# First layer: the decay scan over tokens made by a matrix product in the loop instead of scans behind it

## Time and profile before

| | before |
|---|---|
| median of 3 runs | 1755.48 us (1755.27 to 1757.34) |
| profiled execution, its own time | 1756.96 us |
| its span, slowest core (core 5) | 1755.2 us |
| spans of the 8 cores | 1747.2 to 1755.2 us |
| PE / DVE / ACT / POOL busy over the span | 91% / 50% / 42% / 14% |
| granted clock, core 5 | 0.958 |

### The profile page before, as it was taken

How to read it: one execution, slowest core, us unless ns; L and a number is a source line. 1 busy time by engine, 2 the same in 40 slices (tenths; PEclk the granted TensorE clock), 3 DMA queues, 4 the chain that set the end, 5 groups by cost and what they waited for, 6 DMA issues and landing times.

```text
span 1755.2 us, 24528 instructions; the slowest of 8 cores (1747.2 to 1755.2 us)
## 1 busy us (share of the span) xinstructions
PE 1589.3 (91%) x8656; PEld 776.0 (44%) x8656; DVE 879.6 (50%) x1627; ACT 730.8 (42%) x1116; POOL 244.9 (14%) x214
## 2 busy tenths in 40 slices
PE   3788888954999998999998999999999999699997
PEld 1344444422644444445554544444444444544443
DVE  4788988787112226756443523742224566421122
ACT  5799999268331124443323312421111224614210
POOL 3223333561010014000000000000010000200002
PEclk7899999975999999999999999999999999699999
DMA  9877767574565758920101011473375001595346
GB/s 276 226 254 259 250 232 227 119 131 150 107 109 94 131 126 180 248 41 1 49 1 36 13 49 48 77 128 50 58 121 109 26 26 38 133 229 97 60 85 96
DMA packets 71686, 205.77 MB, mean 117 GB/s; under 512 B 4304, under 2 KB 6432, under 8 KB 71568
## 3 DMA queue, kind: packets, MB, share of 16 engines
q0 software_dynamic: 40464, 93.84, 31.1%
q1 hardware_dynamic: 31104, 110.38, 18.5%
HBM read 229.10 MB, written 33.82 MB: 150 GB/s over the span
## 4 chain that ended last, share of the span: by engine, by line
PE 73%; ACT 11%; DMA 5%; DVE 4%; issue 3%; POOL 2%; ACTq 1%; DVEq 1%; SPq 0%; POOLq 0%
PE v_h1ps L1252 13%; PE v_h2ps L1269 12%; PE mlp_a L2102 6%; PE mlp_a L2119 6%; ACT scr_s L515 6%; ACT scr_s L508 4%; PE mlp_a L2134 3%; PE ab_bank L1802 3%; PE ab_bank L1795 3%; PE ab_bank L1749 3%; PE ab_bank L1738 3%; PE mlp_r L2134 3%; PE ab_bank L1872 2%; PE ab_bank L1850 2%; DMA wq<-aWq 2%
## 5 line engine op out<-in xcount | busy, mean ns | idle before, releaser
L1252 PE MATMUL v_h1ps<-m_sel_fm,m_w 128*128 128x512 bf16 (+1 forms) x1152 | 229.4, 361 | 1.9 <-DVE m_sel_fm L1106 1.9
L1269 PE MATMUL v_h2ps<-m_w,m_h1q 128*128 128x512 bf16 x1024 | 222.8, 379 | 0.0
L1167 ACT ACTIVATE m_h1q<-v_h1ps,fb_s 128x512 bf16<-128x512 f32 (+1 forms) x144 | 92.2, 641 | 296.3 <-PE v_h1ps L1252 296.2
L1124 DVE SCALAR_TENSOR_TENSOR m_acc<-v_h2ps,w_sel,m_acc 128x512 f32<-128x512 f32 x96 | 72.0, 751 | 245.7 <-PE v_h2ps L1269 217.0
L568 PE MATMUL yps<-ring,wsum 128*32 128x512 f32 (+1 forms) x512 | 149.1, 616 | 25.7 <-POOL wsum L449 25.7
L1252 PEld LDWEIGHTS v_h1ps<-m_sel_fm,m_w 128*128 128x128 bf16 x1152 | 114.1, 100 | 112.6 <-issue 2.4
L652 DVE SCALAR_TENSOR_TENSOR scr_v<-ring,wvs_bc 128x1024 bf16<-128x1024 f32 x128 | 157.2, 1255 | 8.7 <-DMA ring<-x_all 5.9
L1269 PEld LDWEIGHTS v_h2ps<-m_w,m_h1q 128*128 128x128 bf16 x1024 | 100.3, 98 | 120.2
L2070 ACT ACTIVATE gate_prod<-mlp_a 128x512 bf16<-128x512 f32 x64 | 38.2, 597 | 256.8 <-PE mlp_a L2102 256.6
L515 ACT ACTIVATE scr_s<-ring,a_mv 128x1024 bf16<-128x1024 f32 x112 | 127.4, 1139 | 2.4
L508 ACT ACTIVATE scr_s<-ring 128x1024 bf16<-128x1024 f32 x112 | 117.1, 1046 | 17.1 <-DMA ring<-x_all 12.9
(11 more groups left out here) (337 smaller groups left out, 2281.5 us busy)
## 6 DMA issues: line engine op xcount, KB each, us to landing
ring<-x_all SPq DMA_DIRECT2D x64, 1024.0 KB, 10.2
m_w<-fW POOLq DMA_DIRECT2D x15, 2048.0 KB, 15.3
sel_dram<-m_xn SPq DMA_DIRECT2D x32, 264.0 KB, 2.1
y_dram<-x_tok SPq DMA_DIRECT2D x4, 2048.0 KB, 23.0
x_tok<-y_dram SPq DMA_DIRECT2D x16, 512.0 KB, 4.4
x_tok<-y_dram POOLq DMA_DIRECT2D x16, 512.0 KB, 6.1
out<-x_tok SPq DMA_DIRECT2D x4, 2048.0 KB, 29.8
x_tok<-x_all POOLq DMA_DIRECT2D x14, 512.0 KB, 6.1
```

Source lines behind the costliest of these rows:

```text
L1167: s.activation(out=h1q[:, ft * D + r0:ft * D + r0 + w], in_=h1ps[n % 4][:, 0:w], func=AF.Gelu_apprx_tanh, bias=fb1_s[:, q * 8 + ft:q * 8 + ...
L1252: ii = t.matmul(h1ps[n % 4][:, 0:w], lhsT=w1[:, dt * D + ft * P:dt * D + (ft + 1) * P], rhs=sel_fm[:, dt * D + r0:dt * D + r0 + w], start= ...
L1269: ii = t.matmul(h2ps[m % 4][:, :], lhsT=h1q[:, ff * D + rt * P:ff * D + (rt + 1) * P], rhs=w2[:, ff * D + h * 512:ff * D + (h + 1) * 512], ...
```

The diff, cut to its core (semaphore counts and the loading lines on the host left out):

```diff
+def build_scan_consts():
+    t = np.arange(P)
+    lag = t[None, :] - t[:, None]
+    m = np.where(lag >= 0, GAMMA ** np.maximum(lag, 0), 0.0)
+    first = m.copy()
+    first[0, :] = 0.0
+    first[1, 0] = 1.0
+    return {'scan_m': m.astype(np.float32), 'scan_first': first.astype(np.float32),
+            'scan_pow': np.tile(GAMMA ** (t + 1.0), (P, 1)).astype(np.float32)}
...
-        s_fm = at_kib('s_fm', (P, 2 * T), F32, 32)
-        decay = at_kib('decay', (P, T), F32, 100)
...
-        y16 = at_kib('y16', (P, D), BF16, 120)
...
+        scan_m, scan_first, scan_pow = (x_tok[:, (NT - 1) * D + k * P:(NT - 1) * D + (k + 1) * P] for k in range(3))
+        y_tail = y_fm.bitcast(F32)[:, :].rearrange('p (dt t) -> p dt t', dt=ND)[:, :, T // 2 - P:T // 2]
+        y_last = at_kib('y_last', (P, D), F32, 72)[:, :].rearrange('p (dt t) -> p dt t', dt=ND)
+        carry = [yag[:, 8 * k:8 * k + 8] for k in (1, 2)]
         es_ps = ExitStack()
-        yps = [es_ps.enter_context(nc.psum_tensor(f'yps{i}', [P, D], F32)) for i in range(2)]
+        yps = es_ps.enter_context(nc.psum_tensor('yps', [P, D], F32))
+        turn = es_ps.enter_context(nc.psum_tensor('own_turn', [P, D], BF16))
+        mps_sum = es_ps.enter_context(nc.psum_tensor('mean_sum', [P, 512], F32))
         qps = es_ps.enter_context(nc.psum_tensor('qps', [P, D], F32))
-        turn = es_ps.enter_context(nc.psum_tensor('turn', [P, D], BF16))
-        mps_sum = es_ps.enter_context(nc.psum_tensor('mean_sum', [P, 512], F32))
+        ysc = es_ps.enter_context(nc.psum_tensor('ysc', [P, D], F32))
...
+        def y32_of(tt):
+            return y_last if tt == NT - 1 else y_tail
         def x_tile(n):
...
         def tile_of(gi, j):
             return 4 * gi + j
+        def act_done(gi):
+            return 14 * (gi // 2) + (8, 14)[gi % 2]
...
         def lanes_of(gi, j):
...
+            g.dma_start(out=scan_m, in_=cD['scan_m']).then_inc(sem('ld_c'), 16)
+            g.dma_start(out=scan_first, in_=cD['scan_first']).then_inc(sem('ld_c'), 16)
+            g.dma_start(out=scan_pow, in_=cD['scan_pow']).then_inc(sem('ld_c'), 16)
...
-            def state_product(c, side):
-                tt = c + side * (NT // 2)
-                sc = s_fm[:, (c % 2) * T:(c % 2 + 1) * T]
-                g.tensor_tensor(out=x_tok[:, tt * D:(tt + 1) * D], in0=x_tok[:, tt * D:(tt + 1) * D],
-                                in1=sc[:, side::2], op=ALU.mult).then_inc(sem('a_prod'), 1)
             def add_x(i):
...
-            for c in range(ND - 1):
-                g.wait_ge(sem('a_scan'), at('a_scan', 2 * c + 2))
-                for side in range(2):
-                    if c + side >= 2:
-                        g.wait_ge(sem('a_dots'), at('a_dots', 2 * (c - 1) + side))
-                    state_product(c, side)
-                    add_x(2 * c + side)
+            for i in range(2 * (ND - 1)):
+                add_x(i)
...
             def stats(gi, between=None):
                 js = [j for j in range(4) if j not in bn_tiles(gi)]
-                s.drain()
+                k0 = act_done(gi) - 2 * len(js)
+                def next_slot(k):
+                    if k >= 3:
+                        s.wait_ge(sem('a_act'), at('a_act', k - 2))
+                    return scr_s[:, k % 4 * D:(k % 4 + 1) * D]
...
-                    s.activation(out=scr_s[:, q * D:(q + 1) * D], in_=x_tile(n), func=AF.Identity, scale=-1.0 / D,
-                                 accum_out=mv[:, 2 * n:2 * n + 1])
+                    s.activation(out=next_slot(k0 + q), in_=x_tile(n), func=AF.Identity, scale=-1.0 / D,
+                                 accum_out=mv[:, 2 * n:2 * n + 1]).then_inc(sem('a_act'), 1)
...
-                s.drain()
...
-                    ii = s.activation(out=scr_s[:, q * D:(q + 1) * D], in_=x_tile(n), func=AF.Square,
-                                      bias=mv[:, 2 * n:2 * n + 1], accum_out=mv[:, 2 * n + 1:2 * n + 2])
-                ii.then_inc(sem('a_stat'), 1)
+                    s.activation(out=next_slot(k0 + len(js) + q), in_=x_tile(n), func=AF.Square,
+                                 bias=mv[:, 2 * n:2 * n + 1], accum_out=mv[:, 2 * n + 1:2 * n + 2]).then_inc(sem('a_act'), 1)
...
             def q_evict(tt):
...
+            s.drain()
...
+            s.wait_ge(sem('a_yev'), at('a_yev', NT))
...
             def y_rows(gi):
                 tt, g = gi // 2, gi % 2
-                if g == 0 and tt >= 2:
-                    t.wait_ge(sem('a_ysum'), at('a_ysum', tt - 1))
+                if g == 0 and tt >= 1:
+                    t.wait_ge(sem('a_ysum'), at('a_ysum', tt))
...
-                        t.matmul(yps[tt % 2][lanes_of(gi, j), h * 512:(h + 1) * 512], lhsT=wsum_of(gi, j),
+                        t.matmul(yps[lanes_of(gi, j), h * 512:(h + 1) * 512], lhsT=wsum_of(gi, j),
...
             def own_transpose(tt):
...
-                    t.wait_ge(sem('a_yev'), at('a_yev', tt))
+                    t.wait_ge(sem('a_ownev'), at('a_ownev', tt))
...
-            def y_transpose(tt):
+            def y_scan(tt):
                 t.wait_ge(sem('a_ysum'), at('a_ysum', tt + 1))
-                t.wait_ge(sem('a_ownev'), at('a_ownev', tt + 1))
+                if tt >= 1:
+                    t.wait_ge(sem('a_yev'), at('a_yev', tt))
+                m = scan_first if tt == 0 else scan_m
                 for dt in range(ND):
-                    ii = t.transpose(out=turn[:, dt * P:(dt + 1) * P], in_=y16[:, dt * P:(dt + 1) * P],
-                                     identity=cS['ident16'][:, :])
+                    ii = t.matmul(ysc[:, dt * P:(dt + 1) * P], lhsT=y32_of(tt)[:, dt, :], rhs=m, start=True, stop=True)
...
-                y_transpose(tt - 1)
+                y_scan(tt - 1)
...
             def coefs(gi):
                 c0 = 4 * gi
-                v.wait_ge(sem('a_stat'), at('a_stat', gi + 1))
+                v.wait_ge(sem('a_act'), at('a_act', act_done(gi)))
...
-                v.tensor_scalar(out=y16[:, :], in0=yps[tt % 2][:, :], scalar1=mps_sum[:, tt % 2:tt % 2 + 1], scalar2=None,
+                v.tensor_scalar(out=y32_of(tt), in0=yps[:, :].rearrange('p (dt t) -> p dt t', dt=ND), scalar1=mps_sum[:, tt % 2:tt % 2 + 1], scalar2=None,
...
             def y_evict(tt):
                 v.wait_ge(sem('a_ytr'), at('a_ytr', tt + 1))
-                try3 = turn[:, :].rearrange('p (dt t) -> p dt t', dt=ND)
+                ysc3 = ysc[:, :].rearrange('p (dt t) -> p dt t', dt=ND)
                 if tt == 0:
-                    v.tensor_copy(y_fm3[:, :, 0:1], try3[:, :, 1:2])
-                    v.tensor_copy(y_fm3[:, :, 1:P], try3[:, :, 1:P]).then_inc(sem('a_yev'), 1)
+                    v.tensor_copy(carry[0], ysc3[:, :, P - 1])
+                    v.tensor_copy(y_fm3[:, :, 0:P], ysc3).then_inc(sem('a_yev'), 1)
                 else:
-                    v.tensor_copy(y_fm3[:, :, tt * P:(tt + 1) * P], try3).then_inc(sem('a_yev'), 1)
+                    old, new = carry[(tt - 1) % 2], carry[tt % 2]
+                    v.scalar_tensor_tensor(out=new, in0=old, scalar=GAMMA ** P, in1=ysc3[:, :, P - 1], op0=ALU.mult, op1=ALU.add)
+                    for dt in range(ND):
+                        ii = v.scalar_tensor_tensor(out=y_fm[:, dt * T + tt * P:dt * T + (tt + 1) * P], in0=scan_pow,
+                                                    scalar=old[:, dt:dt + 1], in1=ysc[:, dt * P:(dt + 1) * P], op0=ALU.mult, op1=ALU.add)
+                    ii.then_inc(sem('a_yev'), 1)
...
-            v.memset(decay[:, 0:2], 0.0)
-            v.memset(decay[:, 2:HT + 2], GAMMA)
-            v.drain()
             def router_dot(i):
...
-            for c in range(ND):
-                sc = s_fm[:, (c % 2) * T:(c % 2 + 1) * T]
+            def state_product(c, side, lo, hi):
+                tt = c + side * (NT // 2)
+                return v.tensor_tensor(out=x_tok[:, tt * D + lo:tt * D + hi], in0=x_tok[:, tt * D + lo:tt * D + hi],
+                                       in1=mps[c % 2][:, 2 * lo + side:2 * hi:2], op=ALU.mult)
+            v.wait_ge(sem('v0_ldr'), at('v0_ldr', 16))
+            center_router(v, r_bcs[0])
+            v.wait_ge(sem('a_qev'), at('a_qev', NT))
+            for c in range(ND - 1):
+                v.wait_ge(sem('a_mmm'), at('a_mmm', 2 * c + 2))
+                for side in range(2):
+                    state_product(c, side, 0, D).then_inc(sem('a_prod'), 1)
                 if c >= 2:
-                    v.wait_ge(sem('a_prod'), at('a_prod', 2 * (c - 1)))
-                for half in range(2):
-                    v.wait_ge(sem('a_mmm'), at('a_mmm', 2 * c + half + 1))
-                    v.tensor_tensor_scan(out=sc[:, half * HT:(half + 1) * HT], data0=decay[:, 2 * half:2 * half + HT],
-                                         data1=mps[c % 2][:, half * HT:(half + 1) * HT],
-                                         initial=sc[:, HT - 1:HT] if half == 1 else 0.0,
```

(45 more changed lines are left out.)

## The result

| | before | after |
|---|---|---|
| median | 1755.38 us | 1771.95 us |
| ratio to before, 95% interval | | 1.0089 (1.0078 to 1.0101) |
| span, slowest core | 1755.2 us (core 5) | 1771.0 us (core 1) |
| POOL busy over the span | 14% | 12% |

The account below looks back on a forecast made before the run. VectorE was taken to bound the loop once ScalarE's drains went, and TensorE the part behind it. The loop's +14 us and -9 us behind it gave +5 us, 1760.5 us, range 1751 to 1768 us.

Parts of the forecast that it names:

- -9 us for what follows it: Behind the loop: -2 us from TensorE, -8 us from the tail, about 1 us added by the last block's f32 products.
- The price of the operations: VectorE in the loop: eight 128x128 operations 0.26 us apart, 2.1 us, plus about 0.15 us for the carry.
- The growth of a pass: Loop: VectorE's pass grows by 1.65 us, less 0.65 us of slack, so a pass gets 1.0 us longer.
- I take +14 us: Loop: 15 passes give 15 us, of which the first passes, paced by DMA, may swallow 1 or 2.
- The forecast's 1 us for them: Last block, ahead of the tail: its f32 products on TensorE add about 1 us.
- The part behind the loop: After the loop: TensorE bounds with 256 products in 57.9 us; the sum there is -9 us.
- 2 us of TensorE's waits: Behind the loop: without waits TensorE's 256 products take about 56 us instead of 57.9, counted as -2 us.
- 8 us of the tail behind its last product: From TensorE's end to the last statistic: 17.5 us shrink to about 10 with no scan or full product left, -8 us.

## Why the time went up, and why the forecast was too low

The forecast was 1760.5 us, slower by 5, in a range up to 1768. The measured 1771.95 us is 16.6 us slower: the direction held, the size and the range did not. The forecast was the sum of +14 us for the loop and -9 us for what follows it up to the last statistic. Measured were +20.1 and -6.1 us, and 2.6 us more that it had no term for, most of it in the second FFN.

**The main cause** is VectorE's work in the loop. Bringing y to y_fm took one copy of 0.60 us a pass; with the carry it takes nine small operations, 2.15 us. VectorE was already nearly full (it waited 0.65 us of a 16.97 us pass), so the pass grew to 18.01 us. With the nine operations put back to one copy (which leaves the carry out), and all else of the change kept, the kernel took 1756.34 us, 15.6 us less, at 17.00 us a pass.

**The price of the operations: right.** The forecast took them from sixteen operations of the same shape elsewhere, 0.26 us apart, and had 2.25 us with the carry; measured were 2.15. The Trainium skill's "Perfetto Trace Analysis", section "Optimizing Scalar/DVE Operations", gives VectorE about 125 ns of access overhead for each instruction on PSUM; this trace agrees: 1.01 us more for nine instructions than for one over the same 1024 columns (2.15 against 1.14) are 126 ns for each of the eight extra ones. The second operand doesn't explain them: two products of 1024 columns each with one operand in PSUM and one outside it took 2.27 us in the same kernel, 1.14 each, as the plain copy did.

**The growth of a pass: close, in part by luck.** The forecast said 1.0 us, as 1.65 of new work less 0.65 of slack; an undisturbed pass grew by 1.04, as 1.55 less 0.51. Both terms were too large, by 0.10 and 0.14, and the errors nearly cancel. The forecast took the whole wait of 0.65 us for slack; with only the drains taken off the old kernel the pass fell from 16.97 to 16.46 us, so 0.51 was slack. That kernel took 1750.04 us, 5.0 us less. In the changed kernel the same removal is worth nothing: with the drains put back the pass stayed at 18.01 us and the time at 1770.00 us.

**The step that failed is the size of the loop's term, "I take +14 us"**: 15 passes of 1.0 us, less 1 or 2 that the first passes, paced by DMA, would swallow. Nothing was swallowed, and two terms were missing; up to the last addition to y the loop lost 20.1 us. By the medians of the cores:

- 13.8 us in the third to the fourteenth pass, 1.15 each. Most of the 0.11 above the undisturbed pass are three passes of 18.3 to 18.4 us. Passes with 0.35 us more were there before too (17.33 us), but the next one made it up (16.61 us); in the changed kernel none does. What makes these passes longer was not looked for.
- 2.1 us in the first two passes, where the forecast counted 2 us and took 1 or 2 off. The first grew by 0.3 us, the second by 1.9: before the change the second took 16.47 us, the length of a pass without the drains, so it had no slack to give.
- 1.4 us in the last pass, which VectorE doesn't pace: it was 12.5 us and is 13.9, and 13.8 with the nine operations put back to one. The size points to TensorE's f32 products (2.02 us where the transpositions took 0.61), which no run took out. The forecast's 1 us for them was laid on the last block alone, but at the end of the loop they seem to lie on the path twice, here and between the last addition to y and the first product of m (3.6 us before, 4.9 after, on every core): 2.7 us.
- 2.7 us ahead of the first addition to y, where the forecast had nothing. The three new constants are a part of it: they arrive among the first loads, and the last piece of Wv is added 2.0 us later (21.9 to 23.9 us). With them loaded behind Wq that was 22.4 us, but only 0.6 us of it was left at the end of the loop, and the kernel's 1767.84 us has an interval that overlaps the changed kernel's. What else makes up the 2.7 was not isolated. It is no accident of one execution: the second addition to y starts at 80.9 to 81.4 us in the three kernels that load the constants first, at 79.7 with them behind Wq, and at 77.8 to 78.6 in the three without them. The first addition alone tells less, as it differs by 4 us between the cores of one execution before the change, and is at 60.6 us with the one copy.

**The part behind the loop: right in sign, smaller, and read wrongly.** The forecast said that TensorE bounds there and that 10 us would go (2 us of TensorE's waits, 8 us of the tail behind its last product). From the first product of m to the last statistic there went 7.3 us by the medians of the cores; with that part alone changed in the old kernel (and the decay scan left out) 7.7 us went, and the kernel took 1747.45 us, 7.6 us less. TensorE did not bound it before: in the old kernel with only the drains taken off, its 256 products took 55.4 us instead of 57.2 to 60.8 (by core), and the part was 73.4 us long all the same (73.5 before). The chain of waits from 317 to 395 us before has GpSimd's products first, and m's products only at 8.9% (share of the stretch by line):

```profile
by line: POOL x_tok L473 29.8%; DMA x_tok<-x_all 17.3%; issue 9.9%; DVE s_fm L743 9.0%; PE mps L620 8.9%; ACT scr_s L541 5.4%; POOL x_tok L482 5.2%; ACTq L543 3.7%; ACT scr_s L544 2.4%; DVE r_bc L345 1.8%; DVE dot_scr L349 1.6%; DVE a_coef 
```

After, in the stretch from 330 to 405 us, m's products are two thirds of it:

```profile
by line: PE mps L639 64.5%; DVE dot_scr L361 6.1%; PE qps L612 4.7%; ACT scr_s L559 4.2%; DVEq L364 4.0%; issue 3.1%; ACTq L561 3.0%; PE yps L586 2.5%; PE ysc L623 2.4%; ACT scr_s L562 1.8%; DVE x_tok L784 1.6%; DVE x_tok L759 1.2%; ACT L11
```

So the gain is that GpSimd's products, which started 3.9 us apart, two for a piece, left the chain, and TensorE's 6.9 us a piece took over. The tail after TensorE's end is 11.9 us (392.2 to 404.0), where the forecast had 10: VectorE makes two router's dots first and starts the last half products only at 394.2 us, 2.0 us after TensorE's end, a term that the forecast had at nothing.

**Not foreseen: 2.5 us in the second FFN.** Between the MLP of layer b and the last product of the FFN the changed kernel needs 260.0 us instead of 257.5. TensorE waits there for one load of weights; on core 7, from 1470 us on, before and after:

```profile
PE v_h1ps L1252 <- DMA m_w<-fW: 0.3, 1, 0.3
```

```profile
PE v_h1ps L1276 <- DMA m_w<-fW: 3.3, 1, 3.3
```

On all cores it is 0 to 0.8 us before and 2.3 to 3.7 after. The wait is not tied to the main cause, and it varies between executions: it is 0.6 to 3.8 us in the kernel with one copy, 0.2 to 2.8 with the drains back, 0 to 2.2 with the constants late, 0 to 1.6 in the old kernel with only the part behind the loop changed, and 0 to 0.7 with only the drains off. Why that load comes later in the changed kernels was not settled.

The account: 2.7 ahead of the passes, 17.3 in them (2.1, 13.8 and 1.4) and 1.3 for the last f32 products make the 21.3 us that the end of the loop moved; less 7.3 behind the loop, 14.0; with -0.7 on the way to the second FFN and +2.5 in it, 15.8, against 16.6 in the timed medians.

## What to carry to other kernels

When two engines are within half a microsecond of each other, relief on the first is worth only that difference (0.51 us a pass here), and what is put on the second counts in full once that is used up: add up the second engine's pass before moving work to it. Splitting one PSUM read of 1024 columns into nine adds only 8 columns, yet almost doubled its cost (1.14 to 2.15 us). To read what bounds a stage, take the chain of that stage and not the engine that looks busy all the time: TensorE showed a row of 57.9 us without a gap and was not on the chain for most of it. The parts of this change should have been timed apart: the part behind the loop and the drains each made the old kernel faster (by 7.6 and 5.0 us), and the loop's new work cost more than both: with the drains alone removed the loop ended at 309.9 us, in the changed kernel at 335.2. Only the drains' removal is to be had alone; the new part behind the loop needs the scan that the loop's new work makes.

## What the runs showed of the hardware

- Operations of 128x128 f32 out of PSUM with a scalar from SBUF start 0.26 us apart on VectorE, one row of 343 ns each; one copy of 128x1024 f32 out of PSUM to bf16 takes 1.14 us to the next start, and of bf16 in PSUM 0.60 us.
- The f32 products with a 128x128 stationary block appear as two instructions each, of 275 ns beside a weight load of 192 ns; eight blocks take 2.02 us where eight bf16 transpositions take 0.61.
- ScalarE's statistics of 128x1024 start 1.04 and 1.14 us apart whether ordered by a drain or by a semaphore on every operation; without the four drains of a pass the old kernel's pass was 0.5 us shorter, and then set by VectorE.
- GpSimd's product of 128x1024 f32 took 2.4 to 2.7 us behind the loop, VectorE's of the same shape straight out of PSUM, with every second column, 1.14 us to the next start (two in 2.27 us).
